# Expert tiles in two parts: 41 full tiles first and 71 in all, weights copied two tiles ahead, tile steps moved within VectorE's slots

**Profiler page.** How to read it: one execution, slowest core, us unless ns; L and a number is a source line. 1 busy time by engine, 2 the same in 40 slices (tenths; PEclk the granted TensorE clock), 3 DMA queues, 4 the chain that set the end, 5 groups by cost and what they waited for, 6 DMA issues and landing times.

```text
span 893.7 us, 23319 instructions
## 1 busy us (share of the span) xinstructions
PE 803.2 (90%) x6189; PEld 693.6 (78%) x6189; DVE 630.6 (71%) x2489; ACT 579.7 (65%) x2281; POOL 437.7 (49%) x890
## 2 busy tenths in 40 slices
PE   6899999999999999999999999988787687999893
PEld 6878887788888788888878778766567587889893
DVE  2845777777787777778777777888765545665495
ACT  4587777777767777777777677766634345556561
POOL 3012346654465565456656545664544345544352
PEclk9899999999999999999999999988969989999997
DMA  5410000000000000000000000315020012222533
GB/s 183 137 47 10 9 8 18 21 15 18 15 14 15 18 21 16 18 15 14 15 17 15 11 15 11 105 25 139 15 61 21 28 52 59 66 76 76 186 114 116
DMA packets 47065, 40.97 MB, mean 46 GB/s; under 512 B 11153, under 2 KB 40715, under 8 KB 46859
## 3 DMA queue, kind: packets, MB, share of 16 engines
q1 hardware_dynamic: 37240, 25.24, 10.0%
q0 software_dynamic: 4608, 9.48, 3.2%
q10 hardware_dynamic: 5088, 4.76, 1.6%
HBM read 26.28 MB, written 13.18 MB: 44 GB/s over the span
## 4 chain that ended last, share of the span: by engine, by line
PE 69%; issue 9%; DVE 8%; ACT 8%; POOL 3%; DMA 2%; DVEq 0%; POOLq 0%; SPq 0%; ACTq 0%
PE bank L739 9%; PE bank L755 9%; PE bank L769 8%; PE bank L835 7%; PE bank L807 7%; PE bank L740 7%; PE bank L741 7%; PE bank L815 5%; PE bank L941 4%; ACT probs L1049 3%; PE bank L915 1%; PE bank L747 1%; ACT V L1068 1%; ACT V L1066 1%; DVE ffn L1496 1%
## 5 line engine op out<-in xcount | busy, mean ns | idle before, releaser
L562 POOL TENSOR_SCALAR var_x<-mv_x 128x1 f32<-128x1 f32 x96 | 35.1, 365 | 267.2 <-DVE mv_x L1221 266.2
L1049 ACT ACTIVATE probs<-bank,neg_top 128x78 f32<-128x78 f32 x512 | 157.4, 323 | 4.7 <-DVE neg_top L1348 4.6
L1035 ACT ACTIVATE probsT<-bank 78x512 f32<-78x512 f32 x128 | 75.8, 592 | 119.6 <-PE bank L815 119.1
L569 POOL DMA_INDIRECT ye_d<-G,row_out x80 | 81.0, 1013 | 82.5 <-DVE G L1310 74.7
L755 PE MATMUL bank<-xtT,w_now 128*128 128x128 f32 x640 | 90.6, 286 | 27.7 <-issue 22.3
L755 PEld LDWEIGHTS bank<-xtT,w_now 128*128 128x128 f32 x640 | 80.6, 198 | 31.6 <-issue 28.7
L1049 ACT ACTIVATION_READ_ACCUMULATOR probs<-bank,neg_top 128x1 f32 x512 | 105.0, 205 | 0.0
L807 PE MATMUL bank<-G,hT 128*128 128x312 f32 x256 | 94.9, 453 | 0.5 <-ACT G L1084 0.5
L1348 DVE TENSOR_REDUCE neg_top<-bank 128x4 f32<-128x312 f32 x128 | 59.8, 467 | 47.6 <-PE bank L807 46.4
L1014 ACT ACTIVATE G<-bank,w_now 128x128 f32<-128x128 f32 x320 | 91.1, 377 | 1.6 <-PE bank L755 1.5
L835 PE MATMUL bank<-probsT,V 78*64 78x128 f32 x1024 | 87.0, 292 | 2.9 <-ACT V L1068 2.3
(11 more groups left out here) (258 smaller groups left out, 2244.1 us busy)
## 6 DMA issues: line engine op xcount, KB each, us to landing
xt<-xe_d SPq DMA_DIRECT2D x80, 64.5 KB, 1.9
patch<-ctx SPq DMA_DIRECT2D x34, 77.0 KB
rows<-ctx SPq DMA_DIRECT2D x30, 77.0 KB
G<-L_ffn_W SPq DMA_DIRECT2D x1, 2048.0 KB, 8.2
out<-x_res SPq DMA_DIRECT2D x8, 256.0 KB
ye_d<-G,row_out POOLq DMA_INDIRECT x80
xe_d<-pads SPq DMA_DIRECT2D x16, 64.5 KB
G<-L_xattn_Wkv SPq DMA_DIRECT2D x1, 1024.0 KB, 6.3
```

Of the source, the lines that this page charges most:

```text
L569: pool.indirect_dma_start(ye_d, bass.IndirectOffsetOnAxis(ap=row_out[:, i % 8, :], axis=0), ye[:, i % 4, :], None)\
L1035: act.activation(probsT[:, t % 2, :, :].rearrange("p h s -> p (h s)"), PT[0:JN, :], ACT.Copy)\
L1049: ins = act.activation(probs[:, s % 3, i, :], SC[s % 2][:, JN * i:JN * i + JN], ACT.Exp, bias=neg_top[:, s % 2, i:i + 1], accum_out=den[:, ...
```

**Timings so far.**

| | before |
|---|---|
| time, median of 3 runs | 896.01 us (895.18 to 897.27) |
| profiled execution: its time, span | 895.41 us, 893.7 us |
| PE busy | 803.2 us (90%) |
| DVE busy | 630.6 us (71%) |
| ACT busy | 579.7 us (65%) |
| POOL busy | 437.7 us (49%) |
| chain that ended last | PE 69%, issue 9%, DVE 8%, ACT 8% |

**Task.**

```python
x = x + jnp.tanh(g_xattn[0]) * _L0_xattn_ref(_layernorm(x), ctx_2048, ...)   # attention, 16 heads
x = x + jnp.tanh(g_ffn[0]) * _L0_ffn_ref(_layernorm(x), ...)                 # quantised, conv, silu
x = x + jnp.tanh(g_xattn[1]) * _L1_xattn_ref(_layernorm(x), ctx_2048, mask_BxS2_if0, ...)
x = x + jnp.tanh(g_ffn[1]) * _L1_ffn_ref(_layernorm(x), ...)
...
def _L1_ffn_ref(x, Wg, W1, b1, W2, b2):                 # D 128, FF 512, 8 experts, top 2
    gate_logits = xs @ Wg
    weights, sel = jax.lax.top_k(gate_logits, TOP_K)
    weights = jax.nn.softmax(weights, axis=1)
    h = jax.nn.relu(jnp.einsum('td,edf->etf', xs, W1) + b1[:, None, :])
    out_e = jnp.einsum('etf,efd->etd', h, W2) + b2[:, None, :]
    picked = out_e[sel, tok[:, None]]
    out = jnp.einsum('tk,tkd->td', weights, picked)
```

**Patch.** The first part takes only FULL = 48 - 7 = 41 tiles, each full of rows of batches 0 to 23. What is left over of these rows joins the second part of 30 tiles, whose table has 16 bins (8 of old full tiles that are over, 8 of the remaining rows); 71 tiles in all instead of 80. Rows of an expert are now consecutive, so padding is written once. W1 is copied two tiles ahead (`take_weight(i + 2)`), W2 in the step of the tile itself into four buffers instead of two. VectorE's second tile step of a slot stands at the head of the slot's work in slots 1 and 3 of a batch, behind one operation in slot 2, and at the end in slot 0. The sixteen-bin table is worked out over slots and steps in small operations on one row.

```diff
@@ -59,16 +59,17 @@
...
-    CAP = B * S + 384
...
     FIRST = B - 2 * GB
     EARLY_GROUPS = FIRST // GB
-    TILES_A = 2 * FIRST * S // 128 + E
-    TILES_B = 2 * (B - FIRST) * S // 128 + E
-    TILES = TILES_A + TILES_B
+    FULL = 2 * FIRST * S // 128 - (E - 1)
+    OLD = 2 * FIRST * S // 128 + E - 1
+    TILES = 2 * B * S // 128 + E - 1
+    REST = TILES - FULL
...
-    PADS = 2 * E
+    PADS = E
...
@@ -472,15 +478,11 @@
...
-                    if b == B - GB + 2:
-                        pad_experts(sp, 0)
-                    if b == B:
-                        sp.wait_ge(m["s_done"], 4 * B)
-                        sp.dma_start(b2r, a["L1_ffn_b2"].partition_broadcast(128)).then_inc(ld["moe"], 16)
+                        sp.dma_start(b2r[:, :, :], a["L1_ffn_b2"].partition_broadcast(128)).then_inc(ld["moe"], 16)
 
             program(sp, slot)
             for i in range(2):
@@ -497,15 +499,14 @@
             for i in range(2):
                 sp.wait_ge(m[f"scattered{i}"], 16 * FIRST)
             sp.wait_ge(m["tiles_known"], 1)
-            sp.wait_ge(m["padded"], 16 * (E + 1))
             for i in range(TILES):
-                if i == TILES_A - 8:
-                    pad_experts(sp, 1)
-                if i == TILES_A:
+                if i == FULL - 5:
+                    pad_experts(sp)
+                if i == FULL:
                     for o in range(2):
                         sp.wait_ge(m[f"scattered{o}"], 16 * B)
                     sp.wait_ge(m["tiles_known"], 2)
-                    sp.wait_ge(m["padded"], 16 * (2 * E + 1))
+                    sp.wait_ge(m["padded"], 16 * (E + 1))
                 load_tile(i)
 
             out_v = out.rearrange("(t b) s d -> t s b d", b=GB)
...
@@ -766,7 +767,7 @@
                     if i == 3:
                         pe.wait_ge(m["y_taken"], B)
                     for c in range(FFC):
-                        mm = pe.matmul(Y_BANK[j % 2][:, 0:D], hbT[:, (j + 2) % 4, c, :], w2_now[:, j % 2, c, :], start=(c == 0), stop=(c == FFC - 1))
+                        mm = pe.matmul(Y_BANK[j % 2][:, 0:D], hbT[:, (j + 2) % 4, c, :], w2_now[:, (j + 2) % 4, c, :], start=(c == 0), stop=(c == FFC - 1))
                     mm.then_inc(m["y_out"], 1)
 
             def first_rows():
@@ -774,7 +775,7 @@
                 pe.wait_ge(m["exp_ready"], 4 * B)
                 pe.wait_ge(m["pT_ready"], 4 * B)
                 pe.wait_ge(m["V_ready"], V_JOBS)
-                pe.wait_ge(m["rows_known"], 1)
+                pe.wait_ge(m["tiles_known"], 1)
                 transpose_rows(0, 0)
                 transpose_rows(1, 1)
 
...
@@ -1113,9 +1114,9 @@
                 if i == SLOT_STEPS + 3:
                     act.wait_ge(m["gap_ready"], 1)
                     act.activation(gp[:, 1, :], gp[:, 0, :], ACT.Exp).then_inc(m["g_exp"], 1)
-                if i == TILES_A + 7:
+                if i == OLD + 7:
                     for j in range(4):
-                        act.wait_ge(m[f"ye_st{j}"], 16 * (TILES_A // 4))
+                        act.wait_ge(m[f"ye_st{j}"], stored_rows(j, OLD))
                     act.wait_ge(m["G_done"], 16 * NG)
                     act.wait_ge(m["y_done"], B)
                     act.wait_ge(m["q_ready"], B)
@@ -1123,7 +1124,8 @@
                     for t in range(EARLY_GROUPS):
                         act.dma_start(yg[t], y_v[t]).then_inc(m[f"got{t % EARLY_GROUPS}"], 16)
             for j in range(4):
-                act.wait_ge(m[f"ye_st{j}"], 16 * (TILES // 4))
+                act.wait_ge(m[f"ye_st{j}"], stored_rows(j, TILES))
+            act.wait_ge(m["moe_sum"], 2 * GB)
             for t in range(EARLY_GROUPS, NG):
                 act.dma_start(yg[t], y_v[t]).then_inc(m[f"got{t % EARLY_GROUPS}"], 16)
 
...
+            scratch, scratch2 = plan[:, 17, 0:E], plan[:, 18, 0:E]
+
+            def whole(dst, src, shift):
+
+                row(dve.tensor_scalar(scratch, src, 1.0 / 128, shift, ALU.mult, ALU.add))
+                row(dve.tensor_scalar(scratch2, scratch, MAGIC, None, ALU.add))
+                row(dve.tensor_scalar(dst, scratch2, -MAGIC, None, ALU.add))
+
+            def old_counts():
+
+                dve.wait_ge(m["n_done"], 1)
+                row(dve.tensor_copy(old_n, COUNT[0:1, :]))
+                whole(old_full, old_n, -63.5 / 128)
+                row(dve.memset(expert_next, 1.0))
+                row(dve.memset(expert_next[:, E - 1:E], float(1 - E)))
+                row(dve.memset(expert_next[:, wide - 1:wide], 0.0))
+
+            def old_ends():
+
+                whole(old_tiles, old_n, 63.5 / 128)
+                row(dve.tensor_tensor_scan(old_end, old_full, zero_row[0:1, 0:E], 0.0, ALU.add, ALU.add))
+                row(dve.tensor_tensor(old_past, old_end, old_full, ALU.subtract))
+                row(dve.scalar_tensor_tensor(old_first, old_past, -128.0, first_row[0:1, :], ALU.mult, ALU.add))
+                row(dve.tensor_tensor(old_next, old_first[:, 1:E], old_first[:, 0:E - 1], ALU.subtract))
+
+            def old_done():
+
+                row(dve.tensor_scalar(scratch, old_past, -1.0, float(FULL), ALU.mult, ALU.add))
+                row(dve.scalar_tensor_tensor(bin_at[:, 0:E], scratch, 0.0, old_full, ALU.max, ALU.min))
+                row(dve.tensor_copy(bin_at[:, E:wide], old_tiles))
+                row(dve.tensor_tensor(bin_n[:, 0:E], old_tiles, bin_at[:, 0:E], ALU.subtract))
+                row(dve.tensor_copy(first_twice.rearrange("p (a e) -> p a e", a=2), first_row[0:1, :].unsqueeze(1).broadcast_to([1, 2, E])))
+
+            def parts(size, bins, table):
+
+                past, prod = (table[:, size * bins * i:size * bins * (i + 1)].rearrange("p (t e) -> p t e", e=bins) for i in range(2))
+                sums = table[:, 2 * size * bins:2 * size * bins + 3 * size].rearrange("p (i t) -> p i t", i=3)
+                return past, prod, sums
+
+            def bins_past(end, first, size, bins, table):
+
+                past, prod, sums = parts(size, bins, table)
+                row(dve.tensor_tensor(past, end.unsqueeze(1).broadcast_to([1, size, bins]),
+                                      tile_no[:, 0:size].unsqueeze(2).broadcast_to([1, size, bins]), ALU.is_le))
+                row(dve.tensor_scalar(sums[:, 0, :], tile_no[:, 0:size], 128.0, first, ALU.mult, ALU.add))
+
+            def bin_rows(step_of, at, size, bins, table):
+
+                past, prod, sums = parts(size, bins, table)
+                row(dve.tensor_tensor(prod, past, step_of.unsqueeze(1).broadcast_to([1, size, bins]), ALU.mult))
+                row(dve.tensor_reduce(sums[:, 1, :], prod, AX.X, ALU.add))
+                row(dve.tensor_tensor(tile_at[:, 0, at:at + size], sums[:, 0, :], sums[:, 1, :], ALU.add))
+
+            def bin_experts(at, size, bins, table):
+
+                past, prod, sums = parts(size, bins, table)
+                row(dve.tensor_tensor(prod, past, expert_next[:, 0:bins].unsqueeze(1).broadcast_to([1, size, bins]), ALU.mult))
+                row(dve.tensor_reduce(sums[:, 2, :], prod, AX.X, ALU.add))
+                dve.tensor_scalar(tile_at[:, 1, at:at + size], sums[:, 2, :], float(E - 1), None, ALU.min).then_inc(m["tiles_known"], 1)
+                dve.wait_ge(m["tiles_known"], 1 + int(at > 0))
+
+            def all_counts():
+
+                dve.wait_ge(m["n_done"], 2)
+                row(dve.tensor_copy(all_n, POS[0:1, :]))
+                dve.tensor_tensor(pad_row[:, :], all_n, first_row[0:1, :], ALU.add).then_inc(m["rows_known"], 1)
+
+            def all_bins():
+
+                whole(all_tiles, all_n, 63.5 / 128)
+
+            def bin_ends():
+
+                row(dve.tensor_tensor(bin_n[:, E:wide], all_tiles, old_tiles, ALU.subtract))
+                row(dve.tensor_tensor_scan(bin_end, bin_n, zero_row[0:1, 0:wide], 0.0, ALU.add, ALU.add))
+                row(dve.tensor_tensor(bin_past, bin_end, bin_n, ALU.subtract))
+
+            def bin_firsts():
+
+                row(dve.tensor_tensor(bin_past, bin_at, bin_past, ALU.subtract))
+                row(dve.scalar_tensor_tensor(bin_first[:, 0:wide], bin_past, 128.0, first_twice, ALU.mult, ALU.add))
+                row(dve.tensor_scalar(bin_first[:, wide:wide + 1], bin_end[:, wide - 1:wide], -128.0, float(E * CAP), ALU.mult, ALU.add))
+                row(dve.tensor_tensor(bin_next, bin_first[:, 1:wide + 1], bin_first[:, 0:wide], ALU.subtract))
+
+            def take_weight(i):
+
+                e = expert(dve, i, i)
                 need(dve, m["h_out"], i - 3)
                 need(dve, m["hbT_in"], i - 3)
-                dve.tensor_copy(w1_now[:, j % 4, :], eW1[:, e, :]).then_inc(m["w1_in"], 1)
+                dve.tensor_copy(w1_now[:, i % 4, :], eW1[:, e, :]).then_inc(m["w1_in"], 1)
 
             def tile(i, j, n=TILES):
                 if valid(i - 3, n):
-                    e = expert_before(dve, j, 3)
+                    e = expert_before(dve, i, 3)
                     dve.wait_ge(m["y_out"], i - 2)
```

(136 more changed lines are left out.)

5 lines of the change are left out of this document (3 added, 2 removed).

**Estimate beforehand.** The prediction took TensorE to carry the expert stage's stream of tile steps. From 896.0 us it took 17.5 for removed steps and 10 for waits, then added 1 for tables and 0.5 for the end: 870 us, range 861 to 879.

**After the run.** The kernel now needs 4.0% less time.

The changed kernel takes 860.82 us (median of 4 runs, 859.57 to 862.27) beside 896.64 us for the kernel before: ratio 0.9596, 95% interval 0.9559 to 0.9633. The profiled span is 858.3 us instead of 893.7 us, 35.4 us less, and the two traces account for all of it.

The account below looks back on a forecast made before the run.

Parts of the forecast that it names:

- nine steps: Tile steps after the last attention slots: 80 become 71, each 1.92 to 1.99 us, 17.5 us less in the sum.
- longer tables: More one-row operations in the main loop, costing about 1 us.
- the end: Last scatter, gather, add and store keep their shape; three early additions hide in the gather's wait; 0.5 us added.
- The waits in the woven steps: Before W1 matmuls in 26 steps woven into the last slots: 10 us of TensorE's 16.9 us gained, some waits returning.
- the lower end of its range: Whole kernel at 861 us if stalls go altogether and the granted clock is higher.
- The way to a slower kernel: In 13 last slots, in-order VectorE delays W2 results 2 us each, second table 5 us late: about 902 us; slower 0.03.

**Why the prediction was too cautious.**

The forecast was 870 us, 26 us less than before; measured was 860.8 us, 35.8 us less. The gain has two parts, which the runs tell apart: nine tile steps that are no longer there, and waits of TensorE for weight copies in the woven steps, where two tile steps share a slot with attention work.

- **The cut from 80 to 71 tiles.** Alone, without the early copies and the moved steps, it made the kernel 19.2 us faster (899.65 to 880.47 us, ratio 0.9783, interval 0.9751 to 0.9814). The forecast had 16 us for it: nine steps of 1.92 to 1.99 us, 17.5 us, less 1 us for longer tables and 0.5 us for the end. In the trace of the kernel before the last nine steps take 18.2 us, since VectorE's additions stretch a step to about 2 us there, so the price of the steps was right within 1 us.
- **The waits in the woven steps.** Before, VectorE stood waiting 2.80 us for a slot's own matmul and worked through that result before it copied the weights, and TensorE waited for the copy of W1: 16.9 us in five waits. This mechanism was named in the forecast and the runs bear it out. The matmuls behind each of the five waits start 0.10 us after the end of a copy of W1. With 71 tiles, the time fell from 880.5 us to 863.2 us (by 17.2 us, same chip) when both weights were copied two tiles ahead, and to 866.5 us (by 14.0 us) when the tile steps were moved ahead of the slot's waiting work instead. The changed kernel has both, and the two together are worth 16.8 us by the ratios to the kernel before (0.9783 and 0.9596 of 897 us). The forecast took 10 us for them.

**The steps that failed.** Two terms of the sum were wrong in size, the mechanism being right. The waits of the woven steps were priced at 10 us and gave 14.7 us up to step 24. The tile steps 46 to 70, which follow without slots, were put at nothing beyond that and gave 5.2 us. These two were short by 9.9 us together, and the forecast missed by 9.8 us; the other terms nearly cancel:

| term | forecast, us | in the two traces, us |
|---|---|---|
| nine steps less | 17.5 | 18.2 |
| waits of the woven steps (0 to 24) | 10 | 14.7 |
| tables (24 to 46) | -1 | -1.5 |
| steps 46 to 70 | 0 | 5.2 |
| end | -0.5 | -1.6 |
| start | 0 | 0.3 |

**Why 14.7 us and not 10.** Between the copies of transposed rows of step 0 and step 24 TensorE does the same 444 matmuls in both kernels. The view by windows, first of the kernel before, then after (window, us, busy us of PE, PEld, DVE, ACT and POOL, granted clock, DMA share, GB/s):

```profile
675.48:750.41 74.93, 55.99 (x444) 54.43 (x445) 41.86 (x170) 32.99 (x126) 36.07 (x51) 0.93 0.14 40
```
```profile
675.15:735.37 60.22, 53.68 (x444) 52.19 (x445) 40.43 (x167) 32.85 (x126) 33.63 (x48) 0.94 0.16 47
```

TensorE's idle time fell from 18.9 us to 6.5 us, by 12.4 us. The forecast kept 6.9 of the 16.9 us as waits that stay or return; but the 6.5 us are all the idle time that is left, of whatever cause, where the kernel before had 2.0 us beside the 16.9 us. The other 2.3 us are matmul time, which the forecast's 10 us left out: only the lower end of its range, 861 us, allowed for a higher granted clock, and for waits that go altogether. Some matmuls run slower behind a wait. Two stretches of the kernel before, a wait and what follows it:

```profile
693.80:697.76 3.96, 0.00 (x0) 0.03 (x1) 2.74 (x12) 0.02 (x1) 1.26 (x2) 1.00 0.01 2
697.76:701.30 3.54, 3.54 (x19) 3.54 (x20) 1.31 (x6) 0.00 (x0) 2.53 (x7) 0.58 0.19 56
```

TensorE does nothing for 3.96 us and then works 3.54 us at a mean granted clock of 0.58, most of it at the lower level of 1.2 GHz; the eight W1 matmuls of 0.9 to 1.1 us took 1.53 us there. The Trainium skill, "TensorE: Matmul & The Clock Gate", Part 1, says that the clock depends on how busy TensorE has lately been and that the throttled state is the default. The trace agrees here, but not behind every wait: over the 3.5 us behind the five waits for W1 the granted clock was 1.00, 0.58, 0.57, 0.67 and 1.00. The size of this part is unsteady too. With the cut alone, and nearly the same waits, the 444 matmuls took 57.7 us; with both copies early they took 54.8 us; and with W1 alone early, where TensorE still idled 15.8 us in these steps, they took 55.2 us. The idle time is steadier (18.9 us before, 18.4 us with the cut alone), so the 12.4 us are firm, and the 2.3 us are only what these two traces show.

**What came on top: steps 46 to 70, 5.2 us.** Two things make up most of it. The first is step 48. It took 3.86 us before and 1.90 us after. Before, TensorE waited 1.75 us in it for the load of the tile's rows, and that load was late because SyncE, which starts the loads in order, had the second round of padding writes in front of it:

```profile
793.25 0.34 SPq L494 DMA_DIRECT2D xt<-xe_d  x1
794.36 8.35 SPq L333 DMA_DIRECT2D xe_d<-pads  x8
803.51 3.79 SPq L494 DMA_DIRECT2D xt<-xe_d  x4
```
```profile
805.88 0.33 PE L747 MATMUL bank<-ident,xt 128*128 128x128 f32 x1 [1.75 <-DMA xt<-xe_d]
```

The new kernel pads once, in front of the load of tile 36, and there TensorE waits 0.74 us. With the cut alone step 48 took 2.27 us, so most of this belongs to the cut.

The second is the steps around the early gather of the first batches' results (63 to 70). They took 18.4 us before and 15.8 us after. For the same 121 matmuls TensorE was busy 15.4 and 13.5 us, at a mean granted clock of 0.91 and 1.00. This does not follow the waits of the woven steps: the clock was 0.90 here with the cut alone and 0.90 with both copies early, and 1.00 with the moved steps alone and with W2 alone early. What decides it is open, so these 1.9 us of the gain came by luck as far as the runs show; they are more than the 0.2 us by which the time fell below the range.

**What was costed about right.** The new tables were put at 1 us and the stretch from step 24 to 46 grew by 1.5 us, but this is a difference of two larger things. With the cut alone steps 26 to 46 took 3.2 us more than before (48.9 beside 45.7 us). The early copies and moved steps take 1.8 us of it back, for they also end a sixth wait of 2.46 us before W1, in step 28, which lies behind the stretch that the forecast looked at. The tables are dearest in steps 34 to 42, which took 22.1 us instead of 16.9 us, as VectorE works through the sixteen-bin table, in the kernel after:

```profile
764.48 0.63 DVE L1291 TENSOR_TENSOR V<-V,G 1x480 f32<-1x480 f32 x1
765.15 0.64 DVE L1292 TENSOR_REDUCE V<-V 1x30 f32<-1x480 f32 x1
765.83 0.18 DVE L1293 TENSOR_TENSOR tile_at<-V 1x30 int32<-1x30 f32 x1
766.30 0.29 DVE L1338 TENSOR_TENSOR G<-bank,b2r 128x128 f32<-128x128 f32 x1 [0.30 <-DVE tile_at L1293]
```
```profile
766.74 1.13 PE L770 MATMUL bank<-G 128*128 128x128 f32 x8 [1.30 <-DVE G L1338]
```

The biased result comes behind the table's operations and TensorE waits 1.30 us for it. Every run that has the new tables is slow here (21.3 us with the cut alone). The end was put at +0.5 us and was +1.6 us: 0.7 us between the last copy of rows and the last scatter, where VectorE's late additions stand between the last tile steps, and 0.8 us in the last gather. The gather took 4.55 us from issue to the first addition, 3.74 us before, with the DMA engines busy 89% of that time instead of 60%.

**The two ways are largely alternatives.** Alone they gave 17.2 us and 14.0 us, together about 17 us. In the traces, steps 0 to 24 took 76.0 us with neither, 64.7 us with the early copies, 64.9 us with the moved steps and 60.2 us with both, so in this stretch each still adds something to the other. How much the moved steps add to the whole time is not settled: 0.9596 with both and 0.9612 with the early copies alone have intervals that overlap widely, though step 24 comes 2.8 us sooner in the trace with both.

**Both weights had to come early.** With W1 alone two tiles ahead the kernel took 875.3 us (ratio 0.9749, 0.9713 to 0.9786) and TensorE waited 10.8 us for the copy of W2; with W2 alone early 881.3 us (0.9797), no better than neither. Only the pair gives 863.2 us. A first explanation after the result, that the place of the tile step in the slot and not the lead of the copies did it, was wrong: by it the kernel with the early copies alone should have taken 871 us.

The way to a slower kernel, that tile steps put ahead of the slot's chain would hold it up and lead to 902 us, did not come about: in the woven stretch TensorE waits 2.7 us in one wait for a slot's own result.

**What to carry to other kernels.**

Where one engine does its work in a fixed order and prepares operands for another between waits of its own, give every operand of the next step the same lead; moving one copy ahead only moves the wait to the next one. When such waits are priced, look for them over the whole kernel, and expect some slower matmuls behind them, here 2.3 us beside 12.4 us of waiting. Two remedies for one wait are tested apart before they are added up: here they were worth 17.2 us and 14.0 us alone, and about 17 us together. And before two windows are compared, see that they hold the same number of matmuls.

A wait's name in the profile is a first guess. Waits for the same copy of W1 stood under "issue" and under ScalarE's copy of rows; what told them was that the matmuls start 0.10 us after the end of VectorE's copy each time.

**What the hardware showed that was not expected.**

- An operation on one partition is not cheap when its row is long: 0.63 us for 1x480 elements, beside 0.43 us for a copy of 128x516 and 0.29 us for a 128x128 addition.
- The granted clock stayed at 1.00 in a pause of 3.96 us and was 0.58 over the 3.54 us behind it, so here the loss shows not in the pause but in the matmuls after it; behind two of the five waits for W1 (2.38 and 3.32 us) it stayed at 1.00.
